# Sum of v over the tokens, taken from a sum of x and one product, in an attention and experts kernel on one core

## The chip, the core and the metric

The kernel runs on one core of a Trainium2 chip. A core has five engines that run side by side and meet at semaphores: TensorE (PE in the profile; PEld is its loading of the stationary operand), VectorE (DVE), ScalarE (ACT), GpSimd (POOL) and SyncE (SP), which issues DMA transfers. The metric is the device time of one execution in microseconds (us).

## What is computed

Eight sequences of 512 tokens with 128 numbers each go through one layer of attention with cosine and sine features, then a layer of eight experts with two picked per token. Cut to what matters here:

```python
q = (x @ Wq.T + bq); k = (x @ Wk.T + bk); v = (x @ Wv.T + bv)      # 16 heads of 8
def fourier(x, proj):                                              # per head
    p = einsum('blhd,dm->blhm', x, proj) / sqrt(8)
    return concat([cos(p), sin(p)]) / sqrt(128)
kv  = einsum('blhm,blhd->bhmd', fourier(k), v)                     # sum over the tokens l
out = einsum('blhm,bhmd->blhd', fourier(q), kv)
x   = layernorm(x + out @ Wo.T + bo)
x   = layernorm(x + experts(x))                                    # top 2 of 8
```

## The kernel before

The eight sequences b = 0 to 7 are written out one after the other; each is cut into 16 units u of 128x1024 angles. Units 0 to 7 are the k side (kv is summed up), units 8 to 15 the q side (the output is summed up). In a unit, TensorE makes the angles (L470 on the k side, L474 on the q side), VectorE rounds them to whole turns (L917), TensorE takes the turns off again with a product (L483, reduce_turns, one unit later), ScalarE takes two sines, of the angle and of its half (L743, L744), and VectorE or GpSimd squares the second (L925 on VectorE, L1196 on GpSimd for units 1, 3, 4, 6, 8, 10 and 12). The cosine is 1 - 2 sin^2 of the half angle, so the kernel stores the square s and must add, to 4 times or -2 times a product with s, a term that holds only the sum of v over the tokens.

The order on each engine is written out by hand; there is no scheduler. The parts that belong to the change:

- The input of the next sequence, b+1, is transposed in unit 1 of sequence b (L429) and evicted to xT by VectorE (x_evac, L864). The projection v of b+1 is made in unit 15 (L441) and evicted to v_pad with bias and a factor 1/128, KV_SCALE (v_evac, L949).
- kv_product (L503) sums kv over units 4 to 11 of the program. VectorE evicts the sum as kvT in unit 11 (L929).
- kv_turn, in unit 12, transposes kvT with two products (L514, L515; the second with 4 times the unit matrix) and adds minus_2 (all -2) times v_pad for each of the four tiles of 128 tokens (L517), which puts -2 times the sum of v in every row. Then kv_mm is raised.
- kv_evac, on VectorE in unit 12, waits for kv_mm and copies the result to kv_c (L936) and kv_pad (L937). kv_c feeds c_product (L524), kv_pad feeds out_product (L538), which begins in unit 13.
- VectorE's list for unit u: moments, logits and base of the sequence before in some units, the turns of u, the square of unit u-2, and then x_evac (u = 1), kv_evac (u = 12) or v_evac (u = 15). out_product in unit 13 also waits for base (L996).

A product of 4-byte numbers is two instructions on TensorE, so the four of L517 are eight. After the sequences come the experts, 72 tiles (L683, L692), which the change does not touch. Below are the functions that the diff touches and what calls them.

Of the kernel before, what the change touches and what calls it, by code (L numbers as in the profile page):

```python
# [27 lines left out]
P = 128  # L28
# [54 lines left out]
def build(nc, x, proj, Wq, bq, Wk, bk, Wv, bv, Wo, bo, W1, b1, W2, b2, Wr, br,  # L83
# [8 lines left out]
    with ctx:  # L92
# [10 lines left out]
        ident4 = sb("ident4", [P, P])  # L103
        minus_2 = sb("minus_2", [P, P])
        minus_half = sb("minus_half", [P, 2])

        w_raw = sb("w_raw", [P, 4, P])
        wo_perm = sb("wo_perm", [P, P])
# [68 lines left out]
        def take(n):  # L177
# [40 lines left out]

            "angles", "rounded", "reduced", "sines", "sq_v", "sq_p",

            "xT_mm", "xT_ev", "q_mm", "q_ev", "k_mm", "k_ev", "v_mm", "v_ev", "split", "parts_out",

            "kvT_mm", "kvT_ev", "kv_mm", "kv_ev", "c_mm", "c_ev", "out_mm", "out_ev", "wo_mm",

# [193 lines left out]
        def _(pe):  # L418
# [91 lines left out]
            def kv_turn(b):  # L510

                wait(pe, "kvT_ev", 1, b, 1)
                o = misc[:, 0, :]
                pe.matmul(o[:, 0:P], kvT[:, 0, :], ident[:, :], start=True, stop=True, skip_group_check=True)  # L514
                pe.matmul(o[:, P:2 * P], kvT[:, 1, :], ident4[:, :], start=True, stop=False, skip_group_check=True)  # L515
                for t in range(LT):
                    mm = pe.matmul(o[:, P:2 * P], minus_2[:, :], dense(v_pad[:, t, :, :]),  # L517
                                   start=False, stop=(t == LT - 1), skip_group_check=True)
                mm.then_inc(s["kv_mm"], 1)

            def c_product(b):

# [332 lines left out]
        def _(dve):  # L855
# [6 lines left out]
            def x_evac(b):  # L862
                wait(dve, "xT_mm", 1, b, 1)
                dve.tensor_copy(xT[:, :], misc[:, 0, :]).then_inc(s["xT_ev"], 1)  # L864

            def permuted(w, bank, col):

                dve.tensor_copy(wT[:, w, :].rearrange("p (d h) -> p d h", d=DH),
                                bank[:, col:col + P].rearrange("p (h d) -> p d h", d=DH))
# [62 lines left out]
            def kv_evac(b):  # L932
                wait(dve, "kv_mm", 1, b, 1)

                wait(dve, "out_mm", HG, b, 0)
                dve.tensor_copy(kv_c[:, :], misc[:, 0, P:2 * P])  # L936
                dve.tensor_copy(dense(kv_pad[:, :, :, :].rearrange("p a g w -> p (a g) w")),  # L937
                                misc[:, 0, 0:2 * P].rearrange("p (g a d) -> p g a d", a=HG, d=DH))\
                    .then_inc(s["kv_ev"], 1)

            def c_evac(b):
# [70 lines left out]
            dve.wait_ge(s["v_zero"], 2)  # L1012
            dve.wait_ge(s["consts"], 1 + LT)
            v_evac(0, 1)
            dve.wait_ge(s["raw_T"], 3)
            dve.tensor_copy(woT[:, :], misc[:, 0, 0:P]).then_inc(s["raw_ev"], 1)

# [4 lines left out]
            def body(b, ph):  # L1022
                first = isinstance(b, int) and b == 0
                last = isinstance(b, int) and b == BATCH - 1
                for u in range(UNITS):

                    for step, piece in (() if first else BEFORE_ROUND):
                        if u == step:
                            piece(b - 1)
                    round_turns(b, ph, u)  # L1030
                    if u == 11:
                        kvT_evac(b)
                    for step, piece in (() if first else AFTER_ROUND):
                        if u == step:
                            piece(b - 1)
                    if u == 14:
                        c_evac(b)
                    if not (first and u < 2):
                        square(b, u - 2)
                    for step, piece in (() if first else AFTER_SQUARE):  # L1040
                        if u == step:
                            piece(b - 1)
                    if u == 1 and not last:
                        x_evac(b + 1)
                    if u == 12:
                        kv_evac(b)
                    if u == 15 and not last:
                        v_evac(b + 1, 0)
# [301 lines left out]
```

## Time and profile before

| | us |
|---|---|
| median of 3 runs (559.41 to 563.16) | 561.38 |
| the profiled execution | 556.91 |
| its span, first to last instruction | 555.1 |
| TensorE busy (share of the span) | 481.2 (87%) |
| VectorE busy | 420.8 (76%) |
| ScalarE busy | 409.5 (74%) |
| GpSimd busy | 410.7 (74%) |
| mean granted TensorE clock (share of full speed) | 0.940 |

The sequences fill the time from about 20 to 355 us; the experts follow. The shares of busy time are means over parts with different limits; what sets the time of a part is read from the chain of waits and the timeline. The end of a matmul is modelled, so a small overlap of two rows on TensorE is no error. On VectorE the durations of neighbours overlap by a little too.

### The profile page before, as it was taken

The page shows a single profiled execution, that of the slowest core. Times are in us where ns is not written, and L with a number is a line of the kernel's source. Part 1 is how long each engine was busy: PE and PEld are TensorE (multiplying, and loading weights), DVE is VectorE, ACT ScalarE, POOL GpSimd, SP SyncE. Part 2 cuts the span into 40 slices and gives each one's busy share as a digit, 9 for nine tenths or more (in the row PEclk, how much of TensorE's full clock was granted, in tenths as well). Part 3 has the DMA queues.
Part 4 walks back from the last instruction along what each step waited for, and adds up shares of the span by engine and source line. Part 5 has one row for each costly group of instructions (what it writes and reads, how often), then busy time and mean ns, then how long its engine had stood idle before and what let it go on. Part 6 is the DMA issues. An engine that isn't in the chain of part 4 may idle for free.

```text
span 555.1 us, 12554 instructions
## 1 busy us (share of the span) xinstructions
PE 481.2 (87%) x4206; PEld 304.6 (55%) x4206; DVE 420.8 (76%) x880; ACT 409.5 (74%) x538; POOL 410.7 (74%) x464
## 2 busy tenths in 40 slices
PE   5599889999999999999999989874999999999800
PEld 2343344444444444444444344463999999999800
DVE  5479878988988988988988988451777777777564
ACT  2297669789789889799799888423677877777436
POOL 2079949879879889879889876643577777778655
PEclk9599989999999999999999999965999999999955
DMA  7685404405404505505405430713222222222183
GB/s 70 168 242 146 125 1 129 137 23 142 129 17 142 133 14 142 136 11 147 114 8 156 107 114 13 228 33 85 65 74 74 68 75 69 72 70 64 35 312 147
DMA packets 43928, 56.01 MB, mean 101 GB/s; under 512 B 8808, under 2 KB 30938, under 8 KB 43866
## 3 DMA queue, kind: packets, MB, share of 16 engines
q1 hardware_dynamic: 38993, 45.84, 30.7%
q0 software_dynamic: 4352, 9.02, 5.1%
q8 instruction: 34, 0.56, 0.4%
q10 hardware_dynamic: 520, 0.36, 0.2%
q14 instruction: 29, 0.23, 0.1%
HBM read 37.20 MB, written 18.00 MB: 99 GB/s over the span
## 4 chain that ended last, share of the span: by engine, by line
PE 61%; DVE 11%; issue 8%; ACT 7%; POOL 7%; DMA 4%; SPq 0%; ACTq 0%; POOLq 0%; DVEq 0%
PE ang L683 11%; PE misc L692 11%; PE misc L503 8%; PE misc L538 6%; PE ang L483 6%; DVE turns L917 5%; PE ang L474 4%; DVE feats L925 4%; PE ang L470 3%; ACT rows_s L755 2%; PE misc L435 2%; PE misc L549 1%; PE misc L565 1%; PE misc L441 1%; POOL routed_dram L1264 1%
## 5 line engine op out<-in xcount | busy, mean ns | idle before, releaser
L917 DVE TENSOR_SCALAR turns<-ang 128x1024 f16<-128x1024 f32 x128 | 155.3, 1216 | 42.5 <-PE ang L474 24.1
L743 ACT ACTIVATE feats<-ang 128x1024 f32<-128x1024 f32 x128 | 131.8, 1029 | 59.6 <-PE ang L483 57.2
L1196 POOL TENSOR_TENSOR feats<-feats 128x1024 f32<-128x1024 f32 x56 | 106.9, 1912 | 52.0 <-ACT feats L744 51.9
L744 ACT ACTIVATE feats<-ang 128x1024 f32<-128x1024 f32 x128 | 131.6, 1028 | 0.0
L812 ACT ACTIVATE feats<-weights_mem 128x1156 f32 x72 | 83.7, 1164 | 31.2 <-DVE feats L1148 23.0
L925 DVE TENSOR_TENSOR feats<-feats 128x1024 f32<-128x1024 f32 x72 | 101.7, 1413 | 0.7 <-issue 0.6
L1264 POOL DMA_INDIRECT routed_dram<-rows_s,slots x64 | 75.6, 1182 | 18.8 <-issue 18.3
L1292 POOL DMA_INDIRECT expert_dram<-feats x72 | 70.7, 982 | 23.2 <-DVE feats L1148 13.9
L483 PE MATMUL ang<-turns,negi 128*128 128x512 f16 x256 | 78.0, 386 | 7.2 <-DVE turns L917 6.0
L683 PE MATMUL ang<-feats 128*128 128x128 f32 x576 | 77.5, 278 | 1.8 <-DVE feats L1103 1.8
L692 PE MATMUL misc<-feats 128*128 128x128 f32 x576 | 76.1, 275 | 0.0
L683 PEld LDWEIGHTS ang<-feats 128*128 128x128 f32 x576 | 71.3, 195 | 2.1 <-DVE feats L1103 2.1
L692 PEld LDWEIGHTS misc<-feats 128*128 128x128 f32 x576 | 70.1, 192 | 0.1
L538 PE MATMUL misc<-feats,kv_pad 128*32 128x512 f32 x512 | 66.5, 602 | 3.5 <-POOL feats L1196 2.0
L503 PE MATMUL misc<-feats,v_pad 128*32 128x256 f32 x1024 | 69.4, 389 | 0.0
L1111 DVE TENSOR_TENSOR feats<-ang,feats 128x512 f32<-128x512 f32 x72 | 49.8, 691 | 24.5 <-issue 13.0
L470 PEld LDWEIGHTS ang<-proj_stk,weights_mem 72*128 72x128 bf16 x512 | 32.2, 101 | 38.5 <-issue 37.5
L503 PEld LDWEIGHTS misc<-feats,v_pad 128*32 128x32 f32 x1024 | 26.9, 110 | 38.5 <-issue 26.5
L1281 POOL TENSOR_TENSOR feats<-feats 128x128 f32<-128x128 f32 x72 | 31.0, 431 | 22.0 <-issue 10.8
L470 PE MATMUL ang<-proj_stk,weights_mem 72*128 72x128 bf16 x512 | 41.0, 226 | 5.0 <-DMA weights_mem<-parts_dram 4.5
L474 PE MATMUL ang<-weights_mem,proj_stk 72*128 72x512 bf16 x128 | 38.4, 382 | 0.0
L483 PEld LDWEIGHTS ang<-turns,negi 128*128 128x128 f16 x256 | 21.6, 99 | 27.3 <-DVE turns L917 13.3
(151 smaller groups left out, 595.9 us busy)
## 6 DMA issues: line engine op xcount, KB each, us to landing
weights_mem<-parts_dram SPq DMA_DIRECT2D x192, 96.0 KB
parts_dram<-parts SPq DMA_DIRECT2D x16, 384.0 KB, 4.2
feats<-routed_dram SPq DMA_DIRECT2D x72, 65.5 KB, 1.8
feats<-expert_dram SPq DMA_DIRECT2D x16, 256.0 KB, 5.0
x_all<-attn_x SPq DMA_DIRECT2D x8, 256.0 KB, 4.9
weights_mem<-ffn_W SPq DMA_DIRECT2D x8, 256.0 KB, 3.3
out<-feats SPq DMA_DIRECT2D x8, 256.0 KB, 2.0
x_in<-attn_x SPq DMA_DIRECT2D x7, 256.0 KB
```

The costliest lines, as they stand in the source:

```text
L470: mm = pe.matmul(a[:, at:at + FEAT], stk[:, 0, hg, g, tok:tok + P], proj_stk[:, :], start=(g == 0), stop=False, skip_group_check=True)
L483: mm = pe.matmul(ang[:, slot(ph, u), t * 512:(t + 1) * 512], negi[:, :], turns[:, u % 2, t * 512:(t + 1) * 512], start=False, stop=True, s ...
L503: mm = pe.matmul(misc[32 * g:32 * g + 32, 0, 0:2 * FEAT].rearrange("p (a m) -> p a m", a=2), v_pad[:, 2 * half + t, g, hg * PADH:(hg + 1) ...
L538: mm = pe.matmul(misc[32 * g:32 * g + 32, 1, :], kv_pad[:, a, g, hg * PADH:(hg + 1) * PADH], feats[:, 2 * hg + g // 2, a, (g % 2) * LEN:(g ...
L683: mm = pe.matmul(h_bank[r % 2][:, j * P:(j + 1) * P], w_now[:, r % W_RING, j * P:(j + 1) * P], xgT[:, r % 2, :], start=True, stop=True)
L692: mm = pe.matmul(y_bank[r % 2][:, 0:P], hidT[:, r % 2, j * P:(j + 1) * P], w_now[:, r % W_RING, AT_W2 + j * P:AT_W2 + (j + 1) * P], start= ...
L743: act.activation(f[:, 0, :], a, ACT.Sin, scale=TWO_PI)
L744: act.activation(f[:, 1, :], a, ACT.Sin, scale=TWO_PI / 2).then_inc(s["sines"], 1)
L812: act.activation(w_now[:, r % W_RING, :], experts[:, bass.ds(x_e, 1), :].rearrange("p a n -> p (a n)"), ACT.Copy)\
L917: dve.tensor_scalar(turns[:, u % 2, :], ang[:, slot(ph, u), :], MAGIC, -MAGIC, ALU.add, ALU.add)\
L925: dve.tensor_tensor(f, f, f, ALU.mult).then_inc(s["sq_v"], 1)
L1196: pool.tensor_tensor(f, f, f, ALU.mult).then_inc(s["sq_p"], 1)
```

## The change

The sum over the tokens of v is linear in x: it is Wv times the sum of x, plus 512 times the bias. The changed kernel uses this. VectorE sums xT over the tokens (sum_x, a reduction of 128x512 to 128x1, into one of two places by b), in unit 2 of the sequence before; for b = 0 it does so in the setup. TensorE multiplies that column, repeated 128 times by a stride of zero, with wv_sum, which is wT of v times -2/128, in one product in place of four. The bias goes in at the eviction: the two copies of kv_evac become sums with bv_sum, which holds zeros in its first half and -2 * 512 times the scaled bias in its second. The setup makes bv_sum and wv_sum. TensorE waits for xs_ok ahead of the product. v itself is still made and used by kv_product.

```diff
             def kv_turn(b):
...
                 pe.matmul(o[:, P:2 * P], kvT[:, 1, :], ident4[:, :], start=True, stop=False, skip_group_check=True)
-                for t in range(LT):
-                    mm = pe.matmul(o[:, P:2 * P], minus_2[:, :], dense(v_pad[:, t, :, :]),
-                                   start=False, stop=(t == LT - 1), skip_group_check=True)
-                mm.then_inc(s["kv_mm"], 1)
+                wait(pe, "xs_ok", 1, b, 1)
+                pe.matmul(o[:, P:2 * P], x_sum[:, b % 2, :].broadcast_to([P, P]), wv_sum[:, :],
+                          start=False, stop=True, skip_group_check=True).then_inc(s["kv_mm"], 1)
...
+            def sum_x(b):
+
+                wait(dve, "xT_ev", 1, b, 1)
+                dve.tensor_reduce(x_sum[:, b % 2, :], xT[:, :], AX.X, ALU.add).then_inc(s["xs_ok"], 1)
...
-                dve.tensor_copy(kv_c[:, :], misc[:, 0, P:2 * P])
-                dve.tensor_copy(dense(kv_pad[:, :, :, :].rearrange("p a g w -> p (a g) w")),
-                                misc[:, 0, 0:2 * P].rearrange("p (g a d) -> p g a d", a=HG, d=DH))\
+                dve.tensor_tensor(kv_c[:, :], misc[:, 0, P:2 * P], bv_sum[:, 1, :], ALU.add)
+                dve.tensor_tensor(dense(kv_pad[:, :, :, :].rearrange("p a g w -> p (a g) w")),
+                                  misc[:, 0, 0:2 * P].rearrange("p (g a d) -> p g a d", a=HG, d=DH),
+                                  bv_sum[:, :, :].rearrange("p k (g a d) -> p (k g) a d", a=HG, d=DH), ALU.add)\
...
             v_evac(0, 1)
+            dve.memset(bv_sum[:, 0, :], 0.0)
+            dve.tensor_scalar(bv_sum[:, 1, :], bv_bc[:, 0, :], -2.0 * LEN, None, ALU.mult)
+            dve.wait_ge(s["raw_ev"], 2)
+            dve.tensor_scalar(wv_sum[:, :], wT[:, 2, :], -2.0 * KV_SCALE, None, ALU.mult)
+            sum_x(0)
...
                     if u == 1 and not last:
                         x_evac(b + 1)
+                    if u == 2 and not last:
+                        sum_x(b + 1)
```

VectorE at the beginning of sequence 1, units 1 to 4, before (turns is the rounding, the two feats rows are squares, xT is x_evac of sequence 2):

```order
L917 TENSOR_SCALAR turns<-ang 128x1024
L925 TENSOR_TENSOR feats<-feats 128x1024
L864 COPY xT<-misc 128x512
L917 TENSOR_SCALAR turns<-ang 128x1024
L925 TENSOR_TENSOR feats<-feats 128x1024
L917 TENSOR_SCALAR turns<-ang 128x1024 x2
L925 TENSOR_TENSOR feats<-feats 128x1024
```

The same place in the changed kernel:

```order
L924 TENSOR_SCALAR turns<-ang 128x1024
L932 TENSOR_TENSOR feats<-feats 128x1024
L866 COPY xT<-misc 128x512
L924 TENSOR_SCALAR turns<-ang 128x1024
L932 TENSOR_TENSOR feats<-feats 128x1024
L871 TENSOR_REDUCE x_sum<-xT 128x1
L924 TENSOR_SCALAR turns<-ang 128x1024 x2
L932 TENSOR_TENSOR feats<-feats 128x1024
```

The reduction now stands between the square made in unit 2 and the turns of unit 3; nothing else has moved.

TensorE in unit 12 of a sequence, before (L474 are the angles, L483 the turns taken off, L575 to L580 the ranks of the sequence before):

```order
L483 MATMUL ang<-turns,negi 128x512 x2
L514 MATMUL misc<-ident,kvT 128x128
L515 MATMUL misc<-ident,kvT 128x128
L517 MATMUL misc<-v_pad,minus 128x128 x4
L575 MATMUL misc<-picks,tri 128x32
L577 MATMUL misc<-picks,ones_b 128x24
L577 MATMUL misc<-picks,ones_b 128x16
L577 MATMUL misc<-picks,ones_b 128x8
L580 MATMUL misc<-picks,ones_b 128x8 x4
L474 MATMUL ang<-weights_mem,proj_stk 128x512 x2
```

And in the changed kernel:

```order
L486 MATMUL ang<-turns,negi 128x512 x2
L517 MATMUL misc<-ident,kvT 128x128
L518 MATMUL misc<-ident,kvT 128x128
L520 MATMUL misc<-wv_sum,x_sum 128x128
L577 MATMUL misc<-picks,tri 128x32
```

One product stands where four stood, in the same place between the transposes of kvT and the ranks. On the other engines no instruction is added, removed or moved.

## Rows read from the trace of the kernel before

**Rows 1.** Stretches of time: busy us (instructions) of each engine, PEclk, DMA share, GB/s

```profile
68.00:72.00 4.00, 2.15 (x18) 0.72 (x18) 4.00 (x4) 2.51 (x3) 1.82 (x1) 1.00 0.00 0
72.00:76.00 4.00, 3.90 (x25) 2.06 (x26) 2.30 (x3) 1.94 (x2) 1.10 (x1) 0.57 0.00 0
...
145.00:186.00 41.00, 39.31 (x366) 18.41 (x362) 35.73 (x57) 35.56 (x43) 35.80 (x36) 1.00 0.34 93
```

The columns after the length are PE, PEld, DVE, ACT and POOL.

**Rows 2.** Chain of waits, sequence 3: start us, us, what

```profile
149.26 0.35 DVE turns L917
...
154.49 1.15 DVE turns L917
...
155.68 0.60 PE ang L483 x2
156.28 1.00 PE misc L503 x16
157.28 1.09 PE misc L549 x8
...
163.34 0.02 ACT parts L729
...
178.00 0.89 PE misc L517 x8
```

**Rows 3.** Timeline, units 1 to 3 of sequence 3: start us, us, engine, line

```profile
151.55 0.68 DVE L864 COPY xT<-misc 128x512 f32<-128x512 f32 x1
...
152.15 1.21 DVE L917 TENSOR_SCALAR turns<-ang 128x1024 f16<-128x1024 f32 x1
...
153.28 1.21 DVE L925 TENSOR_TENSOR feats<-feats 128x1024 f32<-128x1024 f32 x1
...
154.41 1.21 DVE L917 TENSOR_SCALAR turns<-ang 128x1024 f16<-128x1024 f32 x1
...
155.67 0.11 PEld L483 LDWEIGHTS ang<-turns,negi 128*128 128x128 f16 x2 [0.28 <-DVE turns L917]
```

**Rows 4.** Timeline, units 12 and 13 of sequence 3

```profile
177.84 1.06 PE L517 MATMUL misc<-v_pad,minus 128*128 128x128 f32 x8
178.13 1.22 DVE L917 TENSOR_SCALAR turns<-ang 128x1024 f16<-128x1024 f32 x1
...
179.40 0.20 PEld L483 LDWEIGHTS ang<-turns,negi 128*128 128x128 f16 x2 [0.24 <-DVE turns L917]
...
179.56 0.41 DVE L937 COPY kv_pad<-misc 128x256 f32<-128x256 f32 x1
179.89 0.15 DVE L996 TENSOR_TENSOR base<-misc,base 128x8 f32<-128x8 f32 x1
...
180.16 0.19 PEld L538 LDWEIGHTS misc<-feats,kv_pad 128*32 128x32 f32 x8 [0.56 <-ACT feats L744]
```

**Rows 5.** Groups by line and form, VectorE: count, busy us, mean ns, idle before

```profile
L925 DVE TENSOR_TENSOR feats<-feats 128x1024 f32<-128x1024 f32 x72 | 101.7, 1413 | 0.7 <-issue 0.6
...
L949 DVE SCALAR_TENSOR_TENSOR v_pad<-misc,bv_bc 128x512 f32<-128x512 f32 x8 | 5.5, 691 | 2.3 <-PE misc L441 2.2
L864 DVE COPY xT<-misc 128x512 f32<-128x512 f32 x8 | 5.4, 681 | 1.5 <-PE misc L429 1.5
L1009 DVE TENSOR_TENSOR y<-misc,x_all 128x512 f32<-128x512 f32 x8 | 5.4, 680 | 3.1 <-issue 3.1
...
L1002 DVE TENSOR_REDUCE slots<-slot_k 128x8 uint32<-128x64 f32 x8 | 1.7, 217 | 1.2 <-POOL slot_k L1256 0.4
...
L301 DVE CAST parts<-qk_f 128x512 bf16<-128x512 f32 x2 | 0.9, 426 | 0.1
...
L1084 DVE TENSOR_REDUCE feats<-feats 128x72 f32<-128x576 f32 x1 | 0.8, 753 | 0.0
```

**Rows 6.** Timeline of VectorE at the end of the setup

```profile
21.76 2.35 DVE L917 TENSOR_SCALAR turns<-ang 128x1024 f16<-128x1024 f32 x2 [4.59 <-PE ang L470]
```

**Rows 7.** Chain of waits in sequence 1

```profile
72.85 1.86 PE misc L503 x16
74.71 1.64 PE misc L549 x8
```

More of the change, by code:

```diff
@@ L105, in build @@
         minus_half = sb("minus_half", [P, 2])
+        x_sum = sb("x_sum", [P, 2, 1])
+        wv_sum = sb("wv_sum", [P, P])
+        bv_sum = sb("bv_sum", [P, 2, P])
         w_raw = sb("w_raw", [P, 4, P])
@@ L219, in build @@
             "angles", "rounded", "reduced", "sines", "sq_v", "sq_p",
-            "xT_mm", "xT_ev", "q_mm", "q_ev", "k_mm", "k_ev", "v_mm", "v_ev", "split", "parts_out",
+            "xT_mm", "xT_ev", "xs_ok", "q_mm", "q_ev", "k_mm", "k_ev", "v_mm", "v_ev", "split", "parts_out",
             "kvT_mm", "kvT_ev", "kv_mm", "kv_ev", "c_mm", "c_ev", "out_mm", "out_ev", "wo_mm",
```

## The prediction

> **What bounds the kernel now.** Four views, in this order. First the stretches of time: in one sequence of the steady part (145 to 186 us) TensorE is busy 39.31 of 41.00 us, VectorE 35.73, and the granted clock is 1.00, the upper of its two levels [rows 1]. The other four stretches of 41 us between 104 and 309 read the same within 0.03 us of TensorE. So a sequence is nearly full on TensorE, but the share does not say which work sets its length. That is in the second view, the chain of waits over one sequence [rows 2]. The reader should see that it changes engine: it lies on VectorE from 149.26 to 155.63 us (turns, feats, turns), passes to TensorE at 155.68 (L483), stays there with no gap through the products of L503 and L549 until ScalarE takes it at 163.34, returns to TensorE, and names L517 with 0.89 us at 178.00. L517 is the line that the change shortens, and the VectorE stretch before 155.63 is where it adds an instruction. The third and fourth views are the timeline at these two places.
>
> **The new instruction, sum_x.** One reduction of 128x512 numbers per sequence, for b+1 = 1 to 7, between the square and the turns of unit 2 and 3; the one for b = 0 stands in the setup. At that place VectorE works without a gap [rows 3]: xT at 151.55, turns at 152.15, the square at 153.28, the next turns at 154.41, ending at 155.62; TensorE's L483 loads at 155.67 after 0.28 us of waiting for just these turns. What is inserted ahead of turns(3) therefore delays L483 by its whole start-to-start time, and behind L483 the chain has no gap in which it could be made up [rows 2]: the products follow end to end, and ScalarE's L729 starts when they end. VectorE does sit idle a little later, but that idle time lies behind turns(3), and TensorE waits for turns(3) itself.
>
> Its price: this trace has two reductions on VectorE [rows 5], 217 ns for 64 numbers per partition and 753 ns for 576. That is (753 - 217) / 512 = 1.047 ns per number, so 512 numbers take 753 - 64 x 1.047 = 686 ns. VectorE starts the next instruction a little before the last has ended: xT is 0.68 us long and the next starts 0.60 us after it [rows 3], 0.08 us less. Start to start the reduction takes 0.61 us. Bounds: below, the copy of 128x512 out of the same memory, 426 ns [rows 5], less 0.08, is 0.35 us; above, the 576 row with no overlap, 0.75 us. I take 0.61, since the two rows are of the same operation. Seven times 0.61 is 4.3 us (2.4 to 5.3).
>
> The Trainium skill (VectorE: DVE Perf Modes, section "The perf-mode tier table") says that tensor_reduce has no faster mode than one element per cycle, whatever the type; by that the lower bound of 2.4 us falls away and 4.3 stays. The same page, in "The DRAIN you can't avoid", says that the next operation does not start until the pipe is empty; by that each reduction would cost its full 0.686 us, and the seven 4.8. The rows on xT and the turns speak against it, as the next one starts 0.08 us before the end.
>
> In sequence 0 (28 us) and sequence 1 (68 to 72 us) the order of the work is the same and TensorE waits for turns(3) too; I count both at the full 0.61 us. In sequence 7 no reduction stands.
>
> **The removed products.** L517 is eight instructions per sequence (four products of two passes each); two stay, and TensorE saves 6/8 of 0.89, 0.67 us [rows 2]. Does it come through? In the timeline [rows 4] the last of L517 is over by 178.90 us, and what TensorE does next, the angles and then L483, waits 0.24 us at 179.40 for VectorE's turns, which run from 178.13 to 179.35. VectorE's turns don't wait for L517. The next waiting point is L538, whose load stands 0.56 us idle until 180.16; it needs the evicted kv_pad (179.56 + 0.41) and the base of L996, which ends at 180.04. The program puts this wait down to ScalarE, whose instruction had long been done; the eviction and the base are what came last. All of it hangs on VectorE, which goes from turns(12) to the evictions with no gap. TensorE will be done 0.67 us sooner and wait 0.24 + 0.67 us instead. I count the gain at nothing. Its cover is VectorE's queue in units 11 and 12; were that cover gone, it would be worth 8 x 0.67 = 5.4 us.
>
> **The wait for xs_ok** stands ahead of the new product on TensorE; behind it are queued the rank products and the angles. The reduction for sequence b runs in unit 2 of sequence b-1, some 26 units earlier, so it never holds. The stationary operand with stride zero is loaded as any other; at this place 0.67 us of slack covers it.
>
> **The evictions** become sums of PSUM with bv_sum. Both lie on the VectorE stretch that releases L538, so here every nanosecond counts. Copy and sum of 128x512 take 681 and 680 ns (L864, L1009), the strided scalar-tensor-tensor 691 [rows 5]: 0 to 10 ns more per instruction, 16 instructions, 0 to 0.16 us. I take 0.1 us.
>
> **The setup** gets a memset, two scalings of 128x128 and a reduction ahead of woT: none of the first three is larger than the 128x256 eviction of 0.41 us [rows 4], so at most 3 x 0.41 + 0.61 = 1.8 us. VectorE is idle 4.59 us before its first turns, which wait for the angles [rows 6]; that hides them. Without that cover it would be 1.8 us once.
>
> **The sum**: 4.3 + 0.1 + 0 = 4.4 us on the profiled execution's 556.91 us, 561.3 us, a ratio of 1.0079. The median of the three runs is 561.38 us, 0.8% above the profiled one; times 1.0079 it is 565.8 us.
>
> **The rivals.**
> *The delay is made up* (no change, 561.5 us). For it: VectorE idles soon after turns(3), and ScalarE's sines of unit 3 come after the eviction outT and have some slack. Against it: the chain between 155.68 and 163.34 is TensorE end to end [rows 2].
>
> *Faster*: the 0.67 us comes through and the reduction is hidden. It decides from the point at which VectorE's turns(12) end more than 0.24 us before L483 could load. Then 8 x 0.67 = 5.4 us less, 556.0 us. Against it is the 0.24 us wait on VectorE that stands already [rows 4]; the added reduction does not free VectorE.
>
> *Much slower, by the clock*: TensorE now does less and waits longer. In this trace it once was busy for only 2.15 of 4 us (68 to 72 us) and the granted clock of the next stretch was 0.57, close to its lower level of 1.2 GHz [rows 1]; the same sixteen products then took 1.86 us where they take 1.00, and L549 1.64 where 1.09 [rows 2, 7]. One such fall costs 0.86 + 0.55 = 1.4 us. If the five steady sequences fell too, 4.4 + 7 = 11 us more, 573 us; if the one at 72 us only lengthens, 567. Against it: a steady sequence would still be busy about 38.6 of 41.6 us. The Trainium skill (TensorE: Matmul & The Clock Gate, "HAM oscillation — how this bites in real kernels") tells of just this: idle gaps drop the clock, and the work behind each gap starts slow; the fall at 72 us agrees.
>
> *Much slower, by collisions*: work that is moved by 0.6 us on VectorE may meet GpSimd's. A square on VectorE takes 1.21 us at the place above [rows 3], but the mean of all 72 is 1.41 [rows 5], so some are much longer. If one square more doubles in each of six sequences, that is 7.3 us, in half of them 3.6 us: 569 to 573 us. Against it: in the steady sequences GpSimd's work in units 3 to 7 waits for ScalarE, which moves with the same chain.
>
> **How the numbers follow.** The forecast has 0.70, made-up delay 0.10, faster 0.05, clock or collisions 0.15. The likeliest one's own range is 2.4 to 5.5 us, on the median 563.8 to 566.9. To leave out no more than 2 in 10, the range goes down to 562.2 (most of the delay made up) and up to 568.8 (a longer fall of the clock, or collisions in nearly half the sequences). One per cent, about what a measurement of this kernel can tell from no change, is 5.6 us, so the bound is 567.0. Over it lie most of the clock and collision cases (0.13) and the upper tail of the forecast (0.11): slower 0.24. Faster by over 1% needs the faster case and a little more: 0.04. The rest is same, 0.72.
>
> **What would show it.** Right: in each steady sequence a reduction of about 0.69 us between the square and turns(3); L483 behind it waiting some 0.9 us; a sequence of 41.6 us in place of 41.0; L517's line at about 0.22 us with the wait for turns(12) grown to some 0.9 us; the evictions within 10 ns of the copies. Wrong: a period that stays at 41.0 us (made up), one that shrinks (the gain comes through), or a clock under 1.00 between 104 and 309 us.

## The result, and the profile after

| | before | after |
|---|---|---|
| median, us | 558.43 (555.61 to 565.08, 10 executions) | 564.55 (562.56 to 568.19, 10) |
| ratio after / before, 95% interval | | 1.0121 [1.0079, 1.0164] |
| the profiled execution, us | 556.91 | 565.19 |
| its span | 555.1 | 563.3 |
| TensorE busy | 481.2 (87%) | 478.6 (85%) |
| VectorE busy | 420.8 (76%) | 426.2 (76%) |
| mean granted clock | 0.940 | 0.935 |

The changed kernel is slower by 6.1 us, where the forecast had 4.4 more. 565.8 us stands close to the measured 564.55 only by luck, as two errors cancel: the median of the kernel before is 3.0 us below that of the three executions that the forecast started from (they are among the ten), and the loss is 1.7 us larger. The loss is what the working has to explain, so the text below goes by that. The ratios below leave out executions over 1.5% longer than the fastest of their kernel (five of twelve with the reductions late, two of six with the reduction alone, six of 23 of the kernel before beside them), and the profiles of those two edited kernels are of such executions, which lose the time behind the last kv_pad.

To see where the time came from, one mark per sequence is enough: the start of the eviction to kv_pad, which stands once in every sequence.

| kv_pad of sequence | 0 | 1 | 2 | 3 | 4 | 5 | 6 | 7 | end of span |
|---|---|---|---|---|---|---|---|---|---|
| before, us | 50.11 | 97.53 | 138.54 | 179.56 | 220.59 | 261.60 | 302.60 | 341.80 | 555.1 |
| after, us | 53.43 | 101.52 | 143.12 | 184.73 | 226.21 | 267.85 | 309.47 | 348.68 | 563.3 |
| difference | 3.32 | 3.99 | 4.58 | 5.17 | 5.62 | 6.25 | 6.87 | 6.88 | 8.2 |

From sequence 1 to 6 each sequence adds about 0.6 us, and sequence 7, in which no reduction stands, adds 0.01. That is the forecast's term. But 3.3 us are there already at the first mark, and 1.3 us more come behind the last one.

First the steady part. The timeline of the changed kernel in units 2 and 3 of sequence 3, which answers to [rows 3]:

```profile
157.86 1.21 DVE L932 TENSOR_TENSOR feats<-feats 128x1024 f32<-128x1024 f32 x1
...
158.99 0.68 DVE L871 TENSOR_REDUCE x_sum<-xT 128x1 f32<-128x512 f32 x1
...
159.59 2.34 DVE L924 TENSOR_SCALAR turns<-ang 128x1024 f16<-128x1024 f32 x2
...
160.85 0.12 PEld L486 LDWEIGHTS ang<-turns,negi 128*128 128x128 f16 x2 [0.88 <-DVE turns L924]
```

The reduction lasts 0.68 us and the turns start 0.60 us after it. L486 (the L483 of before) waits 0.88 us for them in place of 0.28 [rows 3]: the whole start-to-start time arrives at TensorE.

The same kernel's timeline from the end of unit 11 to unit 13, which answers to [rows 4] (L932 is VectorE's square of unit 9, L1258 a step of GpSimd's to the router's picks):

```profile
182.17 1.22 DVE L932 TENSOR_TENSOR feats<-feats 128x1024 f32<-128x1024 f32 x1
...
182.35 1.28 POOL L1258 TENSOR_SCALAR hot<-hot 128x64 f32<-128x64 f32 x1
...
183.01 0.39 PE L520 MATMUL misc<-wv_sum,x_sum 128*128 128x128 f32 x2
...
184.02 0.10 PEld L577 LDWEIGHTS misc<-picks,tri 128*128 128x128 f16 x1 [0.81 <-POOL picks L1260]
...
184.57 0.20 PEld L486 LDWEIGHTS ang<-turns,negi 128*128 128x128 f16 x2 [0.24 <-DVE turns L924]
...
184.73 0.41 DVE L944 TENSOR_TENSOR kv_pad<-misc,bv_sum 128x256 f32<-128x256 f32 x1
185.06 0.15 DVE L1004 TENSOR_TENSOR base<-misc,base 128x8 f32<-128x8 f32 x1
...
185.33 0.19 PEld L540 LDWEIGHTS misc<-feats,kv_pad 128*32 128x32 f32 x8 [0.56 <-ACT feats L746]
```

And the timeline of the kernel before, at the product that follows L517 there:

```profile
178.85 0.10 PEld L575 LDWEIGHTS misc<-picks,tri 128*128 128x128 f16 x1
```

Two instructions remain of the eight of the products, and they end at about 183.40. TensorE then waits, and not where the forecast put it: the load of L577, which takes the router's picks and begins the ranks, now waits 0.81 us for GpSimd. The same load in the kernel before (L575) followed L517 with no wait. The wait for turns(12) stays at 0.24 us, and the load of L540 at 0.56 as before. So nothing of the 0.67 us reaches out_product.

Groups by line and form on VectorE in the changed kernel (count, busy us, mean ns, idle before):

```profile
L871 DVE TENSOR_REDUCE x_sum<-xT 128x1 f32<-128x512 f32 x8 | 5.4, 674 | 0.0
...
L944 DVE TENSOR_TENSOR kv_pad<-misc,bv_sum 128x256 f32<-128x256 f32 x8 | 3.3, 410 | 0.0
...
L943 DVE TENSOR_TENSOR kv_c<-misc,bv_sum 128x128 f32<-128x128 f32 x8 | 2.2, 278 | 0.0
```

The view of one line of the kernel before gives the copies that these sums replace (minimum/median/maximum ns):

```profile
L937 DVE COPY kv_pad<-misc x8: 405/411/414, 50.1 to 341.8; 128x256 f32<-128x256 f32 x8
```

Sums cost what copies cost: 410 ns against 411 for kv_pad, and 278 on either side for kv_c. The end of the setup, which answers to [rows 6]:

```profile
21.95 1.23 DVE L924 TENSOR_SCALAR turns<-ang 128x1024 f16<-128x1024 f32 x1 [3.55 <-PE ang L473]
```

The four instructions of the setup hold VectorE for 0.89 us (17.23 to 18.12 us). The idle time ahead of the first turns shrinks from 4.59 to 3.55 us, and they start 0.19 us later.

Now sequence 0. The stretches of time of the kernel before (length, busy us of PE, PEld, DVE, ACT, POOL with their counts, PEclk, DMA share, GB/s):

```profile
28.00:32.00 4.00, 3.50 (x41) 1.67 (x44) 3.91 (x5) 4.00 (x5) 1.89 (x1) 0.99 0.75 197
32.00:36.00 4.00, 4.00 (x47) 1.84 (x47) 2.12 (x2) 3.95 (x5) 3.64 (x2) 1.00 0.95 274
```

The same stretches of the changed kernel:

```profile
28.00:32.00 4.00, 3.39 (x24) 1.34 (x26) 4.00 (x5) 3.41 (x4) 1.89 (x1) 0.50 0.77 174
32.00:36.00 4.00, 4.00 (x38) 1.69 (x30) 1.58 (x2) 2.25 (x4) 1.89 (x1) 0.54 0.98 249
```

The granted clock stood at 0.50, its lower level of 1.2 GHz, until 35.7 us (the expectations below have 35.3) in place of 28.0; the instructions in the column of PE fall from 41 to 24 and from 47 to 38. Whether the change did that or the execution was a matter of chance can't be read from one profile each. A second question is raised by the chain of waits. Its rows in the changed kernel for sequence 3, which answer to [rows 2]:

```profile
160.85 0.61 PE ang L486 x2
161.46 1.00 PE misc L506 x16
162.46 1.09 PE misc L551 x8
...
166.48 1.89 POOL feats L1211
...
183.72 0.26 POOL picks L1260
...
184.02 0.19 PE misc L577
```

From 166.48 us to the picks the chain now runs on GpSimd. If GpSimd had become the bound, the added 0.6 us would not be VectorE's alone. The experiments take up both.

### The profile page after: what moved, and what is told of

It reads as the page before. It is cut to its first block, busy times and chain, and to the rows that moved or that the text cites. A ratio compares the mean times of both kernels' runs of the same rounds, so it can differ in the third digit from the quotient of the medians.

```text
span 563.3 us, 12469 instructions
## 1 busy us (share of the span) xinstructions
PE 478.6 (85%) x4158; PEld 300.1 (53%) x4158; DVE 426.2 (76%) x891; ACT 409.8 (73%) x538; POOL 412.2 (73%) x464
## 4 chain that ended last, share of the span: by engine, by line
PE 42%; POOL 27%; DVE 11%; issue 9%; DMA 5%; ACT 3%; SPq 1%; ACTq 0%; POOLq 0%; DVEq 0%
PE ang L685 11%; PE misc L694 11%; POOL feats L1211 8%; PE misc L540 5%; DVE feats L932 4%; DVE turns L924 4%; POOL parts L304 4%; PE ang L486 4%; POOL qk_f L302 3%; POOL routed_dram L1279 3%; POOL parts L306 3%; PE misc L506 2%; PE ang L473 2%; PE ang L477 2%; POOL hot L1258 2%
## 5 line engine op out<-in xcount | busy, mean ns | idle before, releaser
L746 ACT ACTIVATE feats<-ang 128x1024 f32<-128x1024 f32 x128 | 131.4, 1026 | 0.0
L932 DVE TENSOR_TENSOR feats<-feats 128x1024 f32<-128x1024 f32 x72 | 102.7, 1427 | 0.7 <-issue 0.6
L1279 POOL DMA_INDIRECT routed_dram<-rows_s,slots x64 | 76.8, 1200 | 18.8 <-issue 18.3
L486 PE MATMUL ang<-turns,negi 128*128 128x512 f16 x256 | 78.8, 390 | 12.1 <-DVE turns L924 10.8
L506 PE MATMUL misc<-feats,v_pad 128*32 128x256 f32 x1024 | 70.6, 395 | 0.0
L540 PE MATMUL misc<-feats,kv_pad 128*32 128x512 f32 x512 | 66.5, 602 | 3.5 <-POOL feats L1211 2.1
L486 PEld LDWEIGHTS ang<-turns,negi 128*128 128x128 f16 x256 | 21.7, 99 | 32.4 <-DVE turns L924 17.4
```

Of the source, the lines that this page charges most:

```text
L486: mm = pe.matmul(ang[:, slot(ph, u), t * 512:(t + 1) * 512], negi[:, :], turns[:, u % 2, t * 512:(t + 1) * 512], start=False, stop=True, s ...
L506: mm = pe.matmul(misc[32 * g:32 * g + 32, 0, 0:2 * FEAT].rearrange("p (a m) -> p a m", a=2), v_pad[:, 2 * half + t, g, hg * PADH:(hg + 1) ...
L540: mm = pe.matmul(misc[32 * g:32 * g + 32, 1, :], kv_pad[:, a, g, hg * PADH:(hg + 1) * PADH], feats[:, 2 * hg + g // 2, a, (g % 2) * LEN:(g ...
L746: act.activation(f[:, 1, :], a, ACT.Sin, scale=TWO_PI / 2).then_inc(s["sines"], 1)
L932: dve.tensor_tensor(f, f, f, ALU.mult).then_inc(s["sq_v"], 1)
L1279: pool.indirect_dma_start(routed_dram, bass.IndirectOffsetOnAxis(slots[:, k, t:t + 1], 0), rows_s[:, t, :], None).then_inc(s["scattered"], 16)
```

## The experiments

Theory A: the reduction costs its start-to-start time in each sequence because of its place ahead of turns(3), and in sequence 0 it also costs clock. Theory B: the setup, or chance, made the loss in sequence 0. Theory C: the evictions cost time. The period is the time from one kv_pad to the next; the steady sequences are the five between the kv_pad of sequence 1 and that of sequence 6.

### Both sides of the change apart

**The reductions late.** The changed kernel, edited:

```diff
-                    if u == 2 and not last:
+                    if u == 8 and not last:
                         sum_x(b + 1)
```

> The changed kernel with the reduction of sequence b+1 in unit 8 in place of unit 2, where VectorE idled 2.11 us before its next turns. Theory A (the loss is the reduction's place on VectorE, and in sequence 0 a later rise of TensorE's granted clock, 35.3 us in place of 28.0, that follows from it): the steady sequence goes back from 41.6 to 41.0 us, the clock rises at 28 us again, and the time is that of before within 1 us. Theory B (the extra 3.1 us of sequence 0 come from the new setup work, or from chance): the steady sequence is 41.0 but sequence 0 keeps its 3 us, so 3 us over before. Theory C (the evictions with a sum cost something): the sequence stays above 41.0.

The ratio to the kernel before is 1.000 [0.9953, 1.0046]. kv_pad of sequence 0 starts at 49.94 us. The loss goes with the place: the same instructions in unit 8 cost nothing that this interval of 0.5% can show. The period was 41.07 to 41.30 us in four of the steady sequences and 42.50 in one, not 41.02 flat; more on that under the product.

**The reduction alone**, put into the kernel before, with nobody to read its result:

```diff
                     if u == 1 and not last:
                         x_evac(b + 1)
+                    if u == 2 and not last:
+                        sum_x(b + 1)
```

> The kernel before with only the reductions of unit 2 added, seven of them; nothing reads what they write, and the four products and the copies stay. Theory A: steady sequence 41.6 us, sequence 0 longer by 3 us with a late rise of the clock, in all 6 to 8 us over before, like the changed kernel. Theory B (setup or chance in sequence 0): 7 x 0.6 = 4.2 us over before, the clock rising at 28 us. Theory C: under 1 us over before.

The ratio is 1.0103 [1.0035, 1.017], the period 41.63 to 41.73 us. VectorE in its timeline, at unit 2 of sequence 3:

```profile
157.36 0.68 DVE L870 TENSOR_REDUCE x_sum<-xT 128x1 f32<-128x512 f32 x1
157.96 2.44 DVE L923 TENSOR_SCALAR turns<-ang 128x1024 f16<-128x1024 f32 x2
```

No setup, no eviction and no product was changed here, and the loss is that of the full change within its interval. Theory C falls. kv_pad of sequence 0 starts at 51.80 us, so the loss there does not need the changed setup either.

**The product and the evictions alone.** The changed kernel without the reductions of the loop:

```diff
-                wait(pe, "xs_ok", 1, b, 1)
-                pe.matmul(o[:, P:2 * P], x_sum[:, b % 2, :].broadcast_to([P, P]), wv_sum[:, :],
+                wait(pe, "xs_ok", 0, 0, 1)
+                pe.matmul(o[:, P:2 * P], x_sum[:, 0, :].broadcast_to([P, P]), wv_sum[:, :],
...
-                    if u == 2 and not last:
-                        sum_x(b + 1)
```

> The changed kernel without the reductions in the sequences: every sequence uses the sum of x of sequence 0 from the setup, so the sums over the tokens of the later sequences are left out. One product, the sums at the eviction and the new setup stay. Theory A: the 0.67 us that TensorE saves per sequence end in its wait for the turns of unit 12, so the steady sequence is 41.0 us and the time that of before within 1 us, the clock rising at 28 us. Rival: the saving comes through, 8 x 0.67 = 5.4 us under before. Theory B: about 3 us over before, all in sequence 0.

The ratio is 0.9965 [0.9927, 1.0002]: the saved products bring nothing that this measurement can tell from none. In the profiled execution the steady period was even 41.23 to 41.99 us. The excess stands on VectorE between the square of unit 2 and turns(3), 1.33 to 2.07 us from start to start where the kernel before has 1.13 [rows 3]. In the timeline of sequence 3 of this kernel the turns stand so:

```profile
154.48 1.22 DVE L924 TENSOR_SCALAR turns<-ang 128x1024 f16<-128x1024 f32 x1 [0.16 <-remote]
```

"remote" marks a releaser that the profile can't name. The run with late reductions has the same excess in four of five sequences; the profiles of the kernel before have it in no steady sequence, and those of the kernel with only sequence 0 early (below) in none and in one. The two runs with it in nearly every sequence were taken on one chip, and the two with only sequence 0 early on two others, so chip and chance can't be told from the kernel here. Its cause stays open.

**The product freed.** The forecast gave 5.4 us for the products if their cover were gone. Here VectorE's square of unit 9 is moved from behind turns(11) to unit 13, so that turns(12) and the evictions come sooner; the reductions are late:

```diff
+                    if u == 13:
+                        square(b, 9)
                     round_turns(b, ph, u)
...
-                    if not (first and u < 2):
+                    if not (first and u < 2) and u != 11:
                         square(b, u - 2)
```

> As e1, and the square of unit 9 moved on VectorE from unit 11 to unit 13, behind the evictions, so that VectorE's queue no longer covers the saved products. Theory A: turns of unit 12 start about 1.1 us sooner, and L540 starts 0.5 to 0.9 us sooner; the steady sequence is 40.1 to 40.5 us, the time 4 to 7 us under before. Rival (the saving is worth nothing anywhere, or the moved square delays the second half of L540): 41.0 us or more and no gain.

The ratio is 1.041 [1.0346, 1.0474], the period 44.8 to 46.0 us, so the expectation failed by far. Locally it held: from kvT (180.92 us) to the load of L540 (183.62) it took 2.70 us, where the kernel before took 3.50 (176.66 to 180.16). Both waits that had covered the saving, for VectorE's queue and for GpSimd's picks, were shorter or gone, as both came from that one square. GpSimd's step ahead of the picks, which takes 1.28 us beside the square in unit 11 (L1258 above), takes 0.40 without it, in all eight sequences, and TensorE no longer waits for the picks:

```profile
181.46 0.40 POOL L1260 TENSOR_SCALAR hot<-hot 128x64 f32<-128x64 f32 x1
...
182.25 0.10 PEld L577 LDWEIGHTS misc<-picks,tri 128*128 128x128 f16 x1
```

No run has the moved square with all four products, so the share of the products in the 0.80 us is not measured. In the kernel before, the ranks behind the four products end at 179.20 us (L580), 0.06 us ahead of VectorE's slot_m (L991 at 179.26), which needs them and stands ahead of the evictions; by these rows the moved square alone would have brought little. But the square went where GpSimd squares too. The timeline of that kernel in units 12 to 14 of sequence 3:

```profile
182.66 1.89 POOL L1213 TENSOR_TENSOR feats<-feats 128x1024 f32<-128x1024 f32 x1
183.02 0.41 DVE L944 TENSOR_TENSOR kv_pad<-misc,bv_sum 128x256 f32<-128x256 f32 x1
183.43 2.20 DVE L932 TENSOR_TENSOR feats<-feats 128x1024 f32<-128x1024 f32 x1
...
185.68 0.16 PEld L540 LDWEIGHTS misc<-feats,kv_pad 128*32 128x32 f32 x8 [1.87 <-DVE feats L932]
...
185.91 1.89 POOL L1213 TENSOR_TENSOR feats<-feats 128x1024 f32<-128x1024 f32 x1
186.68 2.20 DVE L932 TENSOR_TENSOR feats<-feats 128x1024 f32<-128x1024 f32 x1
```

VectorE's square takes 2.20 us beside GpSimd's, where alone it takes 1.21 [rows 3]; GpSimd's keeps its 1.89. The second half of L540 waits 1.87 us for it. The Trainium skill (SBUF — State Buffer, "SBUF: two separate sides") says that the two engines share a pair of ports which one instruction holds to its end, and that a VectorE instruction with two inputs in SBUF waits for it; these rows agree. So the 0.8 us that came through was paid for with 2 us in two collisions (2.20 less 1.21, twice); the rest of the 3.8 us by which the period grew is not taken apart.

### Sequence 0 and the clock

**Only sequence 0's reduction late**, and the counterpart, **only sequence 0's in unit 2**:

```diff
-                    if u == 2 and not last:
+                    if u == (8 if first else 2) and not last:
```

> The changed kernel, with the reduction that is queued in sequence 0 moved from unit 2 to unit 8; those of sequences 1 to 6 stay in unit 2. In the profile of the changed kernel sequence 0 cost 3.1 us, not 0.6, as TensorE's granted clock came up at 35.3 us in place of 28.0. Theory A, the reduction in sequence 0 is what costs them, since TensorE then idles longer just where the clock has to come up: kv_pad of sequence 0 starts at 49.5 to 50.3 us (changed kernel 53.4), the clock is up by 28.5 us and stays up to 66 us, the steady period is still 41.6 us, and the time is 2 to 3 us under that of the changed kernel, ratio to the kernel before 1.004 to 1.009. Rival B, the setup's four instructions or chance decide the clock: kv_pad of sequence 0 may start as late as 53 us here too, ratio about 1.012.

```diff
-                    if u == 2 and not last:
+                    if u == (2 if first else 8) and not last:
```

> The counterpart: only the reduction queued in sequence 0 stays in unit 2, those of sequences 1 to 6 go to unit 8. Theory A: kv_pad of sequence 0 starts at 51.5 to 53.5 us, with the granted clock at its lower level somewhere between 28 and 35 us; from there the steady period is that of the run with all reductions late, 41.1 to 41.3 us; ratio to the kernel before 1.004 to 1.007. Rival B: kv_pad of sequence 0 may as well start near 50.5 us (0.6 us of reduction only), and the ratio is 1.000 to 1.002.

The two kernels again, for more than one profile each:

> The changed kernel once more, for a second profile of the same instructions. Theory A: kv_pad of sequence 0 starts at 51.5 to 53.5 us again, whether the clock first rises at 26 us and falls back, or rises late; the steady period is 41.6 us. Rival B (chance in the first profile): near 50.7 us with the clock up by 28 us.

> The kernel before once more, for a second profile. Theory A: the clock is up by 26 to 28 us and stays up to 66 us, kv_pad of sequence 0 starts at 49.5 to 50.3 us, the steady period is 41.0 us. Rival B: kv_pad of sequence 0 as late as 52 us in some execution, with the clock low after 28 us.

With sequence 0 late the ratio is 1.004 [1.0011, 1.007] and the period 41.58 us on average, as theory A has it; kv_pad of sequence 0 starts at 48.61 us, even ahead of the expected 49.5, since its first turns started earlier (below). With sequence 0 alone the ratio is 1.002 [0.9986, 1.0053], below what A expected; the steady period is 41.01 to 41.04 us, equal to that of the kernel before. Product, evictions and a reduction in unit 8 together change a steady sequence by nothing there. This profile of the kernel with sequence 0 alone shows the forecast's 0.6 us in sequence 0 with no loss of clock. In its timeline, TensorE's load of turns(3) in sequence 0:

```profile
29.01 0.11 PEld L486 LDWEIGHTS ang<-turns,negi 128*128 128x128 f16 x2 [0.77 <-DVE turns L924]
```

The stretch of time around it, in the same profile:

```profile
28.00:32.00 4.00, 3.40 (x46) 1.63 (x47) 4.00 (x4) 3.79 (x5) 1.97 (x2) 1.00 0.80 196
```

And the same load in the timeline of the changed kernel, executed again:

```profile
28.67 0.13 PEld L486 LDWEIGHTS ang<-turns,negi 128*128 128x128 f16 x2 [0.91 <-DVE turns L924]
```

Its stretch of time:

```profile
28.00:32.00 4.00, 3.33 (x25) 1.23 (x26) 2.88 (x3) 2.96 (x4) 1.40 (x2) 0.57 0.83 205
```

Here the clock had risen ahead of 26 us and fell again about the wait of 0.91 us: the product of L486 behind it lasts 1.03 us, where the one at 25.81 us lasted 0.61. The rival that the setup keeps the clock low falls with this profile. But executions of one kernel differ, so more profiles of the kernels follow.

> The changed kernel a third time. So far what sequence 0 loses depends on when the granted clock first rises, which two profiles of one kernel place differently (before: 28.0 and ahead of 26 us). Theory A: with an early rise (ahead of 26.5 us) the reduction's idle time brings the clock down again between 28 and 32 us, kv_pad of sequence 0 starts at 50.5 to 52 us; with a rise at 27 to 28 us it stays up and kv_pad starts near 50.3 us; with none by 28.3 us it comes as late as 35 us and kv_pad starts at 53 us or later. Rival, the setup's instructions keep the clock low: every profile of this kernel rises after 30 us. The steady period is 41.6 us in every case, the ratio 1.008 to 1.013.

> The kernel before a third time. Theory A: wherever the clock rises (26 to 28 us), it stays up to the end of sequence 0, and kv_pad starts at 48.5 to 50.3 us. Between sequences 0 and 1 kv_pad is 45.9 us apart if the clock holds at 72 to 76 us and 47.4 if it falls; the steady period is 41.0 us.

> Only the reduction of sequence 0 in unit 2, once more. In its first profile the clock rose at 27.3 us, just between the two cases that were costly in the others, and kv_pad of sequence 0 started at 49.7 us. Theory A: the same again if the clock rises between 27 and 28 us, and 50.5 to 53.5 us if it rises ahead of 26.5 or not by 28.3 us. Rival, setting the other sequences late takes the loss of sequence 0 away whatever the clock does: 49.7 us again with a rise at another time. The steady period is 41.0 us.

The ratio of the changed kernel in this last comparison is 1.0113 [1.0058, 1.0169], the first one over again. Theory A lost two parts. In the third profile of the changed kernel the clock rose at 31.2 us and kv_pad started at 50.57 us, where so late a rise was expected to give 53 or more. And in the third profile of the kernel before the clock fell without any reduction, and kv_pad of sequence 0 started at 50.51 us. The stretch of time of that profile:

```profile
28.00:32.00 4.00, 3.88 (x30) 1.69 (x28) 2.63 (x4) 3.00 (x4) 2.23 (x2) 0.57 0.86 197
```

The start of VectorE's first turns varies too, from 20.27 to 21.95 us over all profiles, with no relation to the kernel (before: 21.76, 20.36, 20.60; after: 21.95, 20.47, 20.47). So the time of sequence 0 is best taken from there to kv_pad:

| profile | reduction in unit 2 of sequence 0 | first turns to kv_pad, us | clock in 28 to 32, 32 to 36 us |
|---|---|---|---|
| before | none | 28.35 | 0.99, 1.00 |
| before, second | none | 28.34 | 1.00, 1.00 |
| before, third | none | 29.91 | 0.57, 1.00 |
| reductions late | none | 28.34 | 1.00, 1.00 |
| product only | none | 28.35 | 1.00, 1.00 |
| only sequence 0 late | none | 28.34 | 1.00, 1.00 |
| only sequence 0 in unit 2 | one | 28.93 | 1.00, 1.00 |
| the same, second | one | 29.99 | 0.63, 1.00 |
| reduction alone | one | 30.50 | 0.74, 0.83 |
| after | one | 31.48 | 0.50, 0.54 |
| after, second | one | 30.34 | 0.57, 1.00 |
| after, third | one | 30.10 | 0.60, 1.00 |
| reduction twice (below) | two | 31.07 | 0.86, 0.71 |

With the clock up, sequence 0 takes 28.34 us without the reduction and 28.93 with it: 0.59 us, as forecast. With the clock down for a while it takes 1.06 to 2.55 us more on top. That happened in one of six profiles without the reduction (the run with the moved square, whose sequence 0 is built otherwise, kept its clock too) and in six of seven with it. The six are of two kinds. In three (after, after third, the second of sequence 0 alone) the clock had not yet risen when the reduction started, at 28.28, 26.81 and 26.87 us, and rose at 35.7, 31.2 and 31.0; there the reduction can't have brought it down, and whether it held it down is open. In the other three it had risen and fell again behind the reduction. Without the reduction TensorE's load of turns(3) waits 0.17 to 0.30 us there, with it 0.46 to 1.36. So the reduction may make the loss of clock likelier, but these counts are too few to show it, and they don't tell what decides in one execution. The Trainium skill (TensorE: Matmul & The Clock Gate, "What's actually happening") says that the clock's watch over activity runs free of the kernel, so that the rise falls at another place in each execution. The three profiles of the kernel before agree as far as they go, with first rises at 28.0 us and twice at about 25.

The next place with the same choice lies between kv_pad of sequence 0 and of sequence 1. With the clock up it takes 45.87 us without the reduction (before, second; reductions late; second of sequence 0 alone) and 46.47 or 46.48 with it (only sequence 0 late; after, third). With a fall somewhere in 72 to 80 us it takes 47.42 to 47.49 without (before, first and third; product only; sequence 0 alone) and 47.75 to 48.09 with (after, first and second; reduction alone). The reduction costs 0.60 us with the clock up, a fall 1.3 to 1.6, and falls came on both sides.

### The reduction twice

```diff
                     if u == 2 and not last:
                         sum_x(b + 1)
+                        dve.tensor_reduce(x_sum2[:, :], xT[:, :], AX.X, ALU.add)
```

> The changed kernel with each of the reductions in unit 2 done twice, the second into a buffer that nobody reads. Theory A, every nanosecond between the square and the turns of unit 3 is on the path: the steady period is 41.6 + 0.6 = 42.2 us, and the ratio to the kernel before is 0.007 over that of the changed kernel beside it, about 1.018, a little more if sequence 0 idles TensorE longer still. Rival, the chain has changed hands in the changed kernel (its chain of waits has a long GpSimd stretch): GpSimd sets the period, which stays under 41.9 us. Rival, the clock: a stretch under 1.00 between 104 and 309 us, period over 43 us.

The period is 42.20 us in every steady sequence, so the second reduction adds 0.59 us as the first did. VectorE in the timeline of unit 2 of sequence 3:

```profile
158.77 0.67 DVE L872 TENSOR_REDUCE x_sum<-xT 128x1 f32<-128x512 f32 x1
159.37 0.67 DVE L1061 TENSOR_REDUCE x_sum<-xT 128x1 f32<-128x512 f32 x1
159.96 2.34 DVE L925 TENSOR_SCALAR turns<-ang 128x1024 f16<-128x1024 f32 x2
```

TensorE's load behind it, in the same timeline:

```profile
161.22 0.11 PEld L487 LDWEIGHTS ang<-turns,negi 128*128 128x128 f16 x2 [1.47 <-DVE turns L925]
```

The wait goes 0.28, 0.88, 1.47 us with no, one and two reductions. The second 0.59 us arrives in full, so GpSimd does not set the period on its own, although the chain of waits of the changed kernel names it for 17 us of a steady sequence: that stretch begins behind a sine of ScalarE (L746, at 165.39 us in sequence 3), which follows TensorE's work behind L486, and so it moves along. The ratio to the kernel before is 1.0239 [1.0163, 1.0316]; that is 0.013 over the changed kernel beside it, where 0.007 was expected; the expected 1.018 lies inside the interval.

No version here beats both kernels. The late reductions come back to the kernel before, and the product alone, which leaves seven of the eight sums out, is at 0.9965 with 1 inside its interval.

## Why the prediction was right or wrong, point by point

Three profiles of each kernel give a sum that can be set beside the forecast's. Means of three, in us; the mean spans are 554.9 and 561.0, a difference of 6.1, as between the medians:

| part | before | after | difference | forecast |
|---|---|---|---|---|
| start to kv_pad of sequence 0 | 49.77 | 51.60 | 1.83 | 0.61 |
| to kv_pad of sequence 1 | 46.91 | 47.44 | 0.53 | 0.61 |
| to kv_pad of sequence 6 | 205.09 | 208.06 | 2.97 | 3.05 |
| to kv_pad of sequence 7 | 39.57 | 39.21 | -0.36 | 0 |
| to the end | 213.55 | 214.68 | 1.13 | 0 |

- **The reduction's price and place: right.** Forecast 0.61 us from start to start and 0.686 us long; measured 0.60 and 0.674, all of it at L486 (0.28 to 0.88 us). The two rows of reductions in [rows 5] were the right ones to interpolate. The section "The DRAIN you can't avoid" of the Trainium skill (VectorE: DVE Perf Modes), as the forecast read it, gave the full 0.686; the measured 0.60 decides against that reading. The same section of the Trainium skill adds that an operation that is not held starts earlier; with that the 0.60 agrees.
- **The steady sequences: right.** 2.97 us over five, 41.02 to 41.61 us a sequence, and 41.01 to 41.04 in the first profile of the kernel with only sequence 0 early, whose steady sequences have it late.
- **"I count both at the full 0.61 us": the step that failed, for sequence 0.** Sequence 1 is right: 0.60 where the clock is up on both sides. Sequence 0 was the mis-sized term: 1.83 us on average and 3.32 in the first pair of profiles. The instruction's own part is 0.59 us; the rest goes with the granted clock, which was low for a while in one of three profiles of the kernel before and in all three of the changed one. That the reduction causes this, and not chance, is not shown. The forecast did have a rival in which idle time lets the clock fall, at 1.4 us a fall, and the measured stretches of low clock in sequence 0 cost 1.06 to 2.55 us. But it placed them at 72 us and in the steady sequences. It did not look at 28 us, where the clock is just coming up and where the first pair of profiles lost most. That sequence 0's order of work at this place equals the others' was true and not enough: its clock was not theirs.
- **The removed products are worth nothing: right in the sum, wrong in the cover.** The 0.67 us did not come through (period 41.01 to 41.04 us with the reduction late, ratio 0.9965 for the product alone). But TensorE does not wait 0.9 us for turns(12), as was forecast for this case: that wait stayed at 0.24, and the idle time stands ahead of L577, for GpSimd's picks. There were two covers, and the forecast saw only VectorE's queue. The other, GpSimd's picks, comes late by the same square of VectorE (1.28 us in place of 0.40). With that square moved 0.80 us came through locally, but never in the time.
- **Evictions and the wait for xs_ok: right.** 410 against 411 ns, and the product shows no wait. The load of the repeated column takes 0.30 us (L520), as that of the transpose ahead of it (L518).
- **Setup at nothing: right, 0.05 us on average** (the first turns at 20.96 against 20.91 us), within the spread of the start.
- **The made-up delay, the faster case: did not happen.** The period grew by the full price, twice over with two reductions.
- **Collisions in the steady part: did not happen** in the changed kernel, whose 72 squares on VectorE take 1.41 to 1.43 us on average in three profiles, 1.41 before; the run with the moved square shows what collisions can cost.
- **Sequence 7, -0.36 us, stays open.** It took 39.20 us in one profile of the kernel before and 39.76 in two, and 39.21 or 39.22 in the changed one's three.
- **The end, 1.13 us, stays open.** The three values of each kernel are 213.3, 214.2 and 213.2 us before and 214.6, 215.6 and 213.9 after, so they overlap; the other runs have 212.8 to 214.9, apart from 221.7 (reductions late), 222.8 (reduction alone) and 263.0 (moved square). The clock is below its upper level in part of 360 to 400 us in every profile. With three values a side neither a cause nor chance is shown.

One thing does not add up and is left so: only sequence 0 late (1.004) and only sequence 0 early (1.002) together give 1.006, half of the changed kernel's 1.012. The intervals, 0.003 each side for the two and 0.004 for the third, add up to 0.010 and so span that gap; no run here tells more.

## What to carry to other kernels

Look for the place, not the work: the same reduction of 0.68 us cost 0.60 us a sequence ahead of the turns that TensorE waits for and nothing six units later. Before counting a saved instruction on a full engine, follow each wait behind it, as there may be two covers, and one instruction may be behind both. And in the stretch where the clock is still coming up, time can be lost to the clock with or without the change, so it takes several profiles of the same kernel to price a short added wait.

## What was not expected of the hardware

- The granted clock first rose at 28.0, about 25 and about 25 us in three executions of one kernel, fell again in one of them, and fell or did not at 72 to 80 us. By kv_pad of sequence 1 two profiles of the kernel before differ by 3.0 us (97.53 and 94.57): 1.40 of it lies ahead of the first turns, and 1.55 goes with a fall between the marks of sequences 0 and 1 in one of them. Their steady periods agree within 0.04 us.
- A wait of 0.9 us on TensorE, between stretches of work, was followed by the lower clock in one execution (0.57 in 28 to 32 us). A wait of 0.77 us at the same place was in a second (reduction alone, 0.74) and was not in a third (sequence 0 alone, 1.00).
- VectorE stood idle for a releaser that the profile calls remote: up to 0.90 us ahead of turns(3) in two kernels, and up to 1.37 us in the one with the moved square; the profiles of the other kernels name no such releaser there.
- A GpSimd instruction of 0.40 us (L1258) takes 1.28 us where it starts during a square of VectorE, and VectorE's square of 1.21 us takes 2.20 where it starts during a square of GpSimd.
- The period of two kernels that run the same steady sequences (late reductions) was 41.02 us in one and 41.07 to 42.50 in the other.
